# Two graph-attention layers and a feature-product attention: part of the row gathers staged during the softmax, longer hand-over distances in the first gather, rings for z

## The chip, the cores and the metric

One core of a Trainium2 chip. The metric is the device time of one execution, in microseconds (us). The engines: PE is TensorE (matmuls, transposes), DVE is VectorE, ACT is ScalarE, POOL is GpSimd, SP is SyncE. DMAs are issued from the queues of SP, ACT and POOL.

## What is computed

The kernel computes one layer of a graph network on 6250 nodes with 256 features and 200,000 edges, whose targets are sorted. Of the reference, what matters here is the graph part. It is run twice, the first time with two heads (layer a below) and the second with one (layer b):

```
z  = x @ W
e  = leaky(el[src] + er[dst])           # el, er: z times two small vectors
ex = exp(e - segment_max(e, dst)[dst])
s  = segment_sum(ex, dst)
out = segment_sum(z[src] * ex / s[dst], dst) + b
```

Beside it stand a layer norm of x, an attention by products of features (qkv of each node tile, sums over all nodes of key products times values, then each query against them), and at the end a layer of eight experts.

## The kernel before, in words

Nodes are cut into 50 tiles of 128 rows. The edges are laid out as 1616 steps of 128 edges; the edges of one step all belong to one block of 128 target nodes. The program is a row of stages, each a block that all engines enter and leave together.

**First stage** (first_stage, line 160). The edge lists are loaded, and POOL fetches 26 tiles of them and then 50 rows of targets with indirect DMAs (lines 264, 269; the 50 in five groups of ten in two buffers). VectorE counts in each group (lines 444 and 445, four operations a group) and at the end forms the marks `ends`. Beside that ACT, PE and ACT again turn 50 node tiles into z (lines 540, 478, 545, 486, 549, 552), in two output buffers `zs`, which SP stores to the table `ztab` in DRAM (line 314). In SP's order the zeroing of the er tables (line 290 and the loop after it) and a store of all of x (line 308) stand ahead of the first z store.

**Softmax** (edge_softmax, line 583), in two blocks. In the first block (the lookup) POOL scatters er with 50 indirect DMAs (line 618). Then 101 units of 16 steps look up el: SP loads 512 KB of edge indices, the same for all partitions, into one of four buffers (line 657); VectorE makes a one-hot of them (line 726); ACT issues two loads of 4 KB (line 633); PE does 64 matmuls (lines 675, 678); VectorE reduces them (line 731). In the second block (the scans) VectorE runs segment scans, with small steps of PE and ACT between. POOL and the DMA engines have next to nothing to do in this block.

**Gathers** (gather_and_sum, line 910; gather_and_mix, line 1210). For each step POOL fetches 128 rows of z of 1 KB each with one indirect DMA into one of 16 buffers G (gather_rows, lines 878 to 907):

```
                gated(pool, "pool", s_gs, t * RING + HALF * (n // HALF + 1))
            ...
            pool.indirect_dma_start(G[n][:, :], None, ztab, bass.IndirectOffsetOnAxis(
                ap=idx[:, slot, first + n:first + n + 1], axis=0)).then_inc(s_row[n], 16)
```

So POOL is at most 16 steps ahead of ACT. ACT scales the rows by ex into GS (line 978; 1282 in layer b); PE multiplies by a one-hot of the targets into one of three PSUM buffers (two in layer b; line 1024; 1350); VectorE reads the block number of the step into a register and adds the result to that block of the accumulator `acc` (line 1117; 1426). Each eight steps VectorE makes the one-hots for eight (line 874). The order of each engine's work is written out by hand: a loop over 49 node tiles with 32 steps each, and at a fixed step n of the 32 an engine does a piece of the attention. In the first gather these pieces are, for each tile: xs (ACT, n = 4), its transpose (PE, 9), xT (ACT, 12), two projections (PE, 14 and 17) and their moves (VectorE, 15 and 18), squares and norms (VectorE, 19 and 20), the root (ACT, 23), its use (VectorE, 26 and 27), keys (30, 31), the eight feature products (VectorE, n % 4 == 1, line 157), their eight sums (PE, n % 4 == 3, line 1034) and 16 small sums (PE, 6, line 1042) that VectorE adds at 7 (line 1141). A `ch.link` is an operation after which VectorE waits for its own result. 48 more steps follow the loop, in the first gather after a piece that finishes the key sums. In the second gather the pieces are the query products and their transposes; VectorE divides once per tile (line 1406).

**Second projection** (second_projection, line 1445): z of the second layer from `acc`, tile by tile, with two output buffers; VectorE makes `z_xs` (lines 1489, 1493), PE turns and multiplies (1518, 1525), ACT copies (1544, 1549), VectorE takes el and er (1497). **Experts** (line 1653) is the last stage.

Of the kernel before, what the change touches and what calls it, by code (L numbers as in the profile page):

```python
# [5 lines left out]
ALU = mybir.AluOpType  # L6
# [6 lines left out]
P = 128  # L13
N, C = 6250, 256
E = 200000
NT = 50
# [20 lines left out]
UNITS = (STEPS + UA - 1) // UA  # L37
SLOTS = 4
# [5 lines left out]
MID = NT // 2  # L44

# [114 lines left out]
def first_stage(nc, sb, pb, sem, gated, ident, iota, acc, st, elr, ztab, qtab, xtab, mix, keep, D, T, bias, x, src, dst, W1, al1, ar1, b1, b2,  # L160
# [3 lines left out]
    with ctx:  # L164
# [10 lines left out]
        xs, xT, zs = t("xs", [P, 2, C]), t("xT", [P, 2, 2, P]), t("zs", [P, 2, C])  # L175
# [24 lines left out]
        J = T["ends"][:, 0:NG * P].rearrange("p (k e) -> p k e", e=P)  # L200
# [18 lines left out]
        s_zd = [sem(f"p_z_stored{u}") for u in range(2)]  # L219
# [3 lines left out]
        with nc.Block() as block:  # L223
# [49 lines left out]
            def _(sp):  # L273
# [15 lines left out]
                sp.wait_ge(s_zero, 1)  # L289
                sp.dma_start(D["er1"].rearrange("(p c) h -> p (c h)", c=COLS), zero[:, :]).then_inc(s_ez, 16)  # L290
                for h in range(2):
                    half = D["er2"][h * P * COLS // 2:(h + 1) * P * COLS // 2, :]
                    sp.dma_start(half.rearrange("(p c) h -> p (c h)", c=COLS // 2), zero[:, :]).then_inc(s_ez, 16)
# [12 lines left out]
                for n in range(parts):  # L306
                    sp.wait_ge(s_x[n], 32 if n == parts - 1 else 16)
                sp.dma_start(xtab[0:NT * P, :].rearrange("(k p) c -> p k c", p=P), X[:, :, :]).then_inc(s_x0, 16)
                sp.dma_start(qtab[TOK * P:(TOK + 1) * P, :], X[:, NT - 1, :]).then_inc(s_x0, 16)
                with sp.Fori(0, PAIRS) as i:  # L310
                    for u in range(2):

                        sp.wait_ge(s_zc, i * 2 + (u + 3))
                        sp.dma_start(ztab[bass.ds(i * (2 * P) + u * P, P), :], zs[:, u, :]).then_inc(s_zd[u], 16)
                sp.wait_ge(s_wb, 32)
                sp.wait_ge(s_dz, 4 * 16)
                sp.wait_ge(s_x0, 32)
                for u in range(2):
                    sp.wait_ge(s_zd[u], PAIRS * 16)

            @block.vector
            def _(dve):
# [97 lines left out]
                ch.inc(dve.tensor_scalar(T["first_dst"][:, :], dst_rows[:, 0:1], float(N - 1), None, ALU.min))  # L420
                for k in range(JS):
# [10 lines left out]

                dve.wait_ge(s_bias, 5 * 16)
# [6 lines left out]
                for g in range(NT // NG):  # L440
                    cut = slice(g * NG, g * NG + NG)
                    dve.wait_ge(s_gr[g % 2], 16 * NG * (g // 2 + 1))
                    for op, to in ((ALU.is_lt, less), (ALU.is_equal, equal)):
                        ch.link(dve.tensor_tensor(J, GR[g % 2][:, :, :], bcast(T["node"][:, cut], P), op))
                        ch.link(dve.tensor_reduce(to[:, cut], J, AX_X, ALU.add))
                    dve.sem_inc(s_u, 1)
# [7 lines left out]
                ch.link(dve.tensor_tensor(T["ends"][:, :], dx[:, 2:2 + COLS], dx[:, 1:1 + COLS], ALU.not_equal))  # L454
                ch.link(dve.tensor_scalar(T["ends"][:, :], T["ends"][:, :], -BIG, None, ALU.mult))
                ch.link(dve.tensor_reduce(T["chain"][:, 1:2], T["ends"][:, :], AX_X, ALU.add))
# [3 lines left out]
            def _(pe):  # L460
                pe.wait_ge(s_id, 4)
                pe.sem_inc(s_t, 2)
                pe.sem_inc(s_elr, 2)
                pe.sem_inc(s_zc, 2)
# [16 lines left out]
                def project(j, u):  # L481
                    pe.wait_ge(s_xt, j + 1)
                    gated(pe, "pe", s_elr, j + 1)
                    gated(pe, "pe", s_zc, j + 1)
# [4 lines left out]
                def pairs(first, last_):  # L489
                    with pe.Fori(first, last_) as i:  # L490
                        for u in range(2):
                            turn(i * 2 + (u + 1), 1 - u)
                            project(i * 2 + u, u)
# [24 lines left out]
            def _(act):  # L518
# [19 lines left out]
                def normalised(j, u):  # L538
                    gated(act, "act", s_t, j + 1)
                    act.activation(xs[:, u, :], X[:, bass.ds(j, 1), :].rearrange("p a c -> p (a c)"), ACT.Identity,  # L540
                                   scale=rs[:, bass.ds(j, 1)], bias=shift[:, bass.ds(j, 1)]).then_inc(s_xs, 1)

                def transposed(j, u):
                    act.wait_ge(s_t, j + 3)
                    act.copy(xT[:, u, :, :], pT[u][:, :, :]).then_inc(s_xt, 1)

                def z_out(j, pair, u):
                    act.wait_ge(s_z, j + 1)
                    act.copy(elr[:, bass.ds(j, 1), :].rearrange("p a c -> p (a c)"), pZ[u][:, C:C + 4]).then_inc(s_elr, 1)
                    if pair is not None:  # L550
                        act.wait_ge(s_zd[u], pair * 16)
                    act.copy(zs[:, u, :], pZ[u][:, 0:C]).then_inc(s_zc, 1)

                normalised(0, 0)
                normalised(1, 1)
# [1396 lines left out]
```

## Time and profile before

| | us |
|---|---|
| median of three runs (lowest, highest) | 6188.66 (6186.13, 6193.89) |
| the profiled execution, its own time | 6194.51 |
| its span, first to last instruction | 6192.8 |
| first stage | 0 to 183.4 |
| softmax a: lookup, scans | 183.4 to 505.3, to 587.5 |
| first gather: start, 49 tiles, last 48 steps | to 610.6, to 2584, to 2647 |
| second projection | to 2757.6 |
| softmax b: lookup, scans | to 2981, to 3026 |
| second gather | to 5063 |
| experts | to 6192.8 |

Rows of a timeline give the start in us, the duration, the engine, the line and operation, the shapes, and in brackets the idle time of that engine before it with what released it. The mean granted clock of PE over the span is 0.937.

### The profile page before, as it was taken

Reading aid. Unit: us, or ns where it says so; the run is one execution under the profiler, and the core shown is the slowest. Engines: PE = TensorE matmul, PEld = TensorE weight load, DVE = VectorE, ACT = ScalarE, POOL = GpSimd, SP = SyncE. Lnnn points to the kernel's source line nnn. Section 1 sums busy time; section 2 is a strip of 40 time slices with the busy share of each in tenths; the row PEclk is TensorE's granted clock in tenths of the full one; section 3 lists DMA queues with packets and bytes.
Section 4 is the critical chain, followed back from the end, with each engine's and each line's share of the span. In section 5 each row is a group of like instructions: output and inputs, shape, how many; then the busy total and the mean of one; then the engine's idle time right before and its main releaser. Section 6 shows DMA issues by size and latency. Waiting matters only on the chain. (4 is left out here: it accounts for less than half of the span.)

```text
span 6192.8 us, 139785 instructions
## 1 busy us (share of the span) xinstructions
PE 5052.3 (82%) x33189; PEld 3603.0 (58%) x33189; DVE 3648.0 (59%) x7430; ACT 2807.0 (45%) x6867; POOL 3294.8 (53%) x3539
## 2 busy tenths in 40 slices
PE   5794777777787777759588888888888879999999
PEld 3693444434444444338466666666566648888888
DVE  5788677676766767648766556665555644222222
ACT  4001555555555555520255555555555534444443
POOL 4401777777777777712377777777777740000000
PEclk8896999999999999989799999999999979999999
DMA  6651333333333333338333433333333350000000
GB/s 214 142 182 65 105 110 109 110 111 111 110 109 110 110 110 110 108 73 274 109 115 114 115 113 114 115 114 114 115 115 113 114 156 5 7 5 7 5 7 6
DMA packets 291871, 627.78 MB, mean 101 GB/s; under 512 B 80805, under 2 KB 159267, under 8 KB 291688
## 3 DMA queue, kind: packets, MB, share of 16 engines
q0 software_dynamic: 160832, 428.90, 24.3%
q1 hardware_dynamic: 116660, 195.13, 9.6%
q10 hardware_dynamic: 14328, 3.14, 0.7%
q8 instruction: 23, 0.38, 0.0%
q14 instruction: 28, 0.23, 0.0%
HBM read 582.03 MB, written 44.88 MB: 101 GB/s over the span
## 5 line engine op out<-in xcount | busy, mean ns | idle before, releaser
L890 POOL DMA_INDIRECT g_row<-ztab,g_idx x1616 | 1544.6, 956 | 487.3 <-issue 428.0
L890 POOL DMA_INDIRECT w_row<-ztab,w_idx x1616 | 1531.1, 947 | 486.5 <-issue 428.6
L1350 PE MATMUL w_ps<-w_scaled,w_onehot 128*128 128x257 f32 x3232 | 1128.2, 441 | 348.6 <-ACT w_scaled L1282 232.9
L978 ACT ACTIVATE g_scaled<-g_row,ex 128x128 f32<-128x128 f32 x3232 | 1086.4, 393 | 663.7 <-DMA g_row<-ztab,g_idx 634.3
L1282 ACT ACTIVATE w_scaled<-w_row,ex 128x256 f32<-128x256 f32 x1616 | 812.9, 508 | 861.0 <-DMA w_row<-ztab,w_idx 856.4
L1024 PE MATMUL g_ps<-g_scaled,g_onehot 128*128 128x258 f32 x3232 | 1012.9, 427 | 213.8 <-DVE acc L1117 100.4
L1426 DVE TENSOR_TENSOR acc<-acc,w_ps 128x257 f32 x1616 | 682.2, 422 | 762.9 <-PE w_ps L1350 678.4
L1024 PEld LDWEIGHTS g_ps<-g_scaled,g_onehot 128*128 128x128 f32 x3232 | 594.3, 203 | 779.4 <-ACT g_scaled L978 437.1
L1117 DVE TENSOR_TENSOR acc<-acc,g_ps 128x258 f32 x1616 | 683.7, 423 | 564.5 <-PE g_ps L1024 377.7
L1350 PEld LDWEIGHTS w_ps<-w_scaled,w_onehot 128*128 128x128 f32 x3232 | 531.3, 203 | 676.6 <-ACT w_scaled L1282 541.9
L1034 PE MATMUL g_pK<-g_KF,g_vpad 128*33 128x512 f32 (+2 forms) x800 | 458.1, 658 | 217.8 <-DVE g_KF L157 216.3
L1729 DVE SCALAR_TENSOR_TENSOR acc<-f_pY,f_wt,acc 128x256 f32 (+1 forms) x392 | 172.1, 480 | 787.1 <-PE f_pY L1880 786.7
L1805 ACT ACTIVATE f_h<-f_pH,f_add,f_mul 128x256 f32<-128x256 f32 (+1 forms) x800 | 404.7, 557 | 465.6 <-PE f_pH L1859 464.9
L1337 PEld LDWEIGHTS w_qY<-KVS,w_QT 128*128 128x128 f32 x3136 | 397.8, 191 | 25.3 <-ACT w_QT L1302 12.7
L1337 PE MATMUL w_qY<-KVS,w_QT 128*128 128x33 f32 x3136 | 385.4, 267 | 0.0
L1859 PE MATMUL f_pH<-f_h,f_w 128*128 128x256 f32 (+1 forms) x1600 | 375.2, 377 | 2.9 <-ACT f_h L1805 2.3
L1859 PE MATMUL f_pH<-f_xT,f_w 128*128 128x256 f32 (+1 forms) x1600 | 375.0, 378 | 0.9 <-issue 0.9
L1880 PE MATMUL f_pY<-f_wo,f_h 128*128 128x256 f32 x1568 | 373.8, 381 | 0.4 <-ACT f_h L1805 0.4
L1859 PEld LDWEIGHTS f_pH<-f_xT,f_w 128*128 128x128 f32 x1600 | 302.3, 191 | 42.0 <-issue 1.2
L1859 PEld LDWEIGHTS f_pH<-f_h,f_w 128*128 128x128 f32 x1600 | 296.0, 190 | 46.8 <-issue 9.4
L1880 PEld LDWEIGHTS f_pY<-f_wo,f_h 128*128 128x128 f32 x1568 | 293.4, 190 | 46.6 <-issue 9.0
L1323 PE MATMUL w_qT<-ident,w_QF 128*128 128x128 f32 x1764 | 285.7, 287 | 9.8 <-DVE w_QF L157 9.2
(432 smaller groups left out, 6389.7 us busy)
## 6 DMA issues: line engine op xcount, KB each, us to landing
l_loa<-src_lo_d SPq DMA_DIRECT2D x101, 512.0 KB
l_lob<-src_lo_d SPq DMA_DIRECT2D x101, 512.0 KB
g_row<-ztab,g_idx POOLq DMA_INDIRECT x1616
w_row<-ztab,w_idx POOLq DMA_INDIRECT x1616
xtab<-acc SPq DMA_DIRECT2D x1, 6400.0 KB, 22.4
ztab<-zs SPq DMA_DIRECT2D x50, 128.0 KB, 1.8
g_x<-xtab SPq DMA_DIRECT2D x50, 128.0 KB
ztab<-z_zs SPq DMA_DIRECT2D x50, 128.0 KB
```

The costliest lines, as they stand in the source:

```text
L890: pool.indirect_dma_start(G[n][:, :], None, ztab, bass.IndirectOffsetOnAxis(ap=idx[:, slot, first + n:first + n + 1], axis=0)).then_inc(s_ ...
L978: ins = act.activation(GS[:, m, h * w:h * w + w], G[m][:, h * w:h * w + w], ACT.Copy, scale=T["ex"][:, bass.ds(at + n, 1), h])
L1024: pe.matmul(ps[n % NB][:, :], OH[:, m, :], GS[:, m, :], start=True, stop=True).then_inc(s_mm, 1)
L1034: pe.matmul(pK[h % BANKS][0:rows, :], values, KF[:, h % KEPT * MAIN:(h % KEPT + 1) * MAIN], start=False, stop=False, skip_group_check=True ...
L1117: dve.tensor_tensor(to, to, ps[n % NB][:, :], ALU.add).then_inc(s_add, 1)
L1282: act.activation(GS[:, m, 0:C], G[m][:, :], ACT.Copy, scale=T["ex"][:, bass.ds(at + n, 1), 0]).then_inc(s_gs, 1)
L1337: mm = pe.matmul(flat[:, h * V1:(h + nh) * V1], QT[:, g % 3, c % 4, :], rhs, start=False, stop=c == CH - 1, skip_group_check=True)
L1350: pe.matmul(ps[n % NB][:, :], OH[:, m, :], GS[:, m, :], start=True, stop=True).then_inc(s_mm, 1)
L1426: dve.tensor_tensor(to, to, ps[n % NB][:, :], ALU.add).then_inc(s_add, 1)
L1805: ins = act.activation(h[:, e % 2, c, 0:tiles * P], p[e % 2][:, c, 0:tiles * P], ACT.Relu, bias=add[:, layer, k:k + 1], scale=mul[:, layer ...
L1859: mm = pe.matmul(p[e % 2][:, m, 0:tiles * P], w[:, e, c, m * P:m * P + P], h_of(c), start=c == 0, stop=c == 1)
L1880: mm = pe.matmul(pY[e % 2][:, u, :], h2[:, e % 2, c, u * P:u * P + P], wo[:, e, c, :], start=c == 0, stop=c == 1)
```

## The change

- Three steps of each 16 (n = 3, 9, 15) of layer a and one (n = 15) of layer b are no longer gathered by POOL in the gather. During the softmax POOL gathers those rows, 303 and 101 steps, in chunks of eight into six slots of `acc`; each chunk is stored in DRAM, in the lookup from ACT's queue at set units (a: unit 29 + 25k/8, b: unit 41 + 6k), in the scans from SP's. 27 of 38 chunks (a) and 9 of 13 (b) are gathered in the lookup, the rest in the scans. In the gathers SP loads these rows with plain DMAs into the same buffers G.
- In the first gather the pieces of the attention are moved to other steps: xs to 18 of the tile before and its transpose to 25, xT to 4, projections 6 and 11, their moves 7 and 12, squares 14 and 15, the root 30, its use 27 and 28, the key sums to n % 4 == 1 of four steps later (the last one into the next tile), the small sums 19 and their add 20.
- z goes through a ring of 6 buffers in the first stage and of 10 in the second projection; those loops and the softmax's ACT loop are written out. In the first stage the er zeroing and the store of x (in five parts) stand between z stores, two of the five counts and `ends` are done earlier.

```diff
@@ constants @@
+ZS = 6
+CHUNK = 8
+CHUNKS = 6
+AHEAD = {"a": ((3, 9, 15), 29, 25, 27), "b": ((15,), 41, 48, 9)}
+def staged_steps(L):
+    return [t * 16 + n for t in range(TURNS) for n in AHEAD[L][0]]
@@ first_stage, SyncE @@
-                sp.wait_ge(s_zero, 1)
-                sp.dma_start(D["er1"].rearrange("(p c) h -> p (c h)", c=COLS), zero[:, :]).then_inc(s_ez, 16)
...
-                sp.dma_start(xtab[0:NT * P, :].rearrange("(k p) c -> p k c", p=P), X[:, :, :]).then_inc(s_x0, 16)
...
-                with sp.Fori(0, PAIRS) as i:
...
+                for j in range(NT):
+                    sp.wait_ge(s_zc, j + 1)
+                    sp.dma_start(ztab[j * P:(j + 1) * P, :], zs[j % ZS]).then_inc(s_zd[j % ZS], 16)
+                    if j == 3:
...
+                        sp.dma_start(D["er1"].rearrange("(p c) h -> p (c h)", c=COLS), zero[:, :]).then_inc(s_ez, 16)
+                    if j in (7, 11):
...
+                    if j in range(19, 19 + 6 * parts, 6):
...
@@ first_stage, VectorE @@
+                count(0, J[0])
                 for k in range(JS):
...
+                count(1, J[0])
+                ch.link(dve.tensor_tensor(T["ends"][:, :], dx[:, 2:2 + COLS], dx[:, 1:1 + COLS], ALU.not_equal))
...
-                for g in range(NT // NG):
...
+                for g in range(2, NT // NG):
+                    count(g, J[1])
@@ edge_softmax @@
+        def gather_ahead(pool, numbers):
+            for k in numbers:
+                if k >= CHUNKS:
+                    pool.wait_ge(s_away[k % CHUNKS], k // CHUNKS * 16)
+                for j, at in enumerate(chunks[k]):
+                    pool.indirect_dma_start(acc[:, k % CHUNKS * CHUNK + j, 0:C], None, ztab, bass.IndirectOffsetOnAxis(
+                        ap=T["src_of"][:, at:at + 1], axis=0)).then_inc(s_ahead[k % CHUNKS], 16)
+        def store_rows(eng, k):
+            size, at = len(chunks[k]), k % CHUNKS * CHUNK
+            eng.wait_ge(s_ahead[k % CHUNKS], (k // CHUNKS * CHUNK + size) * 16)
+            eng.dma_start(D["rows" + L][k * CHUNK * P:(k * CHUNK + size) * P, :].rearrange("(j p) c -> p j c", p=P),
+                          acc[:, at:at + size, 0:C]).then_inc(s_away[k % CHUNKS], 16)
...
+                    gather_ahead(pool, range(first))
                     pool.wait_ge(s_tab, 16)
...
+                    away = {begin + pace * k // 8: k for k in range(first)}
+                    for u in range(UNITS):
+                        load_far(u)
+                        if u in away:
+                            store_rows(act, away[u])
+                    for u, k in away.items():
+                        if u >= UNITS:
+                            store_rows(act, k)
...
+                @block.gpsimd
+                def _(pool):
+                    gather_ahead(pool, range(first, len(chunks)))
+                @block.sync
+                def _(sp):
+                    for k in range(first, len(chunks)):
+                        store_rows(sp, k)
...
@@ gather_rows @@
-            pool.indirect_dma_start(G[n][:, :], None, ztab, bass.IndirectOffsetOnAxis(
+            if n not in AHEAD[L][0]:
+                pool.indirect_dma_start(G[n][:, :], None, ztab, bass.IndirectOffsetOnAxis(
...
+def load_rows(sp, gated, rows, G, s_gs, s_row, i, n, L):
+    places = AHEAD[L][0]
+    each = 2 * len(places)
+    at = bass.ds(i * (each * P) + (n // RING * len(places) + places.index(n % RING)) * P, P)
+    gated(sp, "sp", s_gs, i * ROUND + (n + 1))
+    sp.dma_start(G[n % RING][:, :], rows[at, :]).then_inc(s_row[n % RING], 16)
@@ gather_and_sum, steps n at which each hand-over stands @@
-                        if n == 12:
-                            act.wait_ge(s_t, i + 2)
+                            act.wait_ge(s_t, i + 1)
...
-                        if n == 23:
+                        if n == 30:
                             act.wait_ge(s_n2, i + 1)
...
-                    if n % 4 == 3:
-                        key_sums(i, n // 4)
+                    if n % 4 == 1 and n > 1:
+                        key_sums(i, n // 4 - 1)
+                    if n == 19:
...
                         side_sums()
...
@@ second_projection @@
-                with sp.Fori(0, PAIRS) as i:
...
+                for j in range(NT):
+                    sp.wait_ge(s_zc, j + 1)
+                    sp.dma_start(ztab[j * P:(j + 1) * P, :], zs[:, j % Z2, :]).then_inc(s_zd[j % Z2], 16)
```

## Rows read from the trace of the kernel before

**Rows 1.** Windows: from:to, length, busy us and count per engine, PEclk, DMA share, GB/s
```profile
300.00:505.00 205.00, 203.12 (x4448) 200.39 (x4444) 173.53 (x140) 0.00 (x0) 0.00 (x0) 1.00 0.51 180
505.30:587.50 82.20, 15.71 (x64) 10.24 (x64) 66.37 (x59) 11.42 (x11) 0.01 (x1) 0.53 0.00 0
610.60:2584.00 1973.40, 1566.80 (x5191) 816.45 (x5189) 1388.31 (x3183) 1093.58 (x3259) 1498.34 (x1604) 0.94 0.38 110
2647.00:2757.60 110.60, 65.95 (x300) 44.38 (x300) 55.94 (x211) 36.18 (x100) 0.00 (x0) 0.92 0.19 64
2828.00:2981.00 153.00, 138.81 (x5056) 134.20 (x5056) 130.59 (x159) 0.00 (x0) 0.20 (x1) 0.99 0.79 270
5003.00:5063.60 60.60, 49.74 (x92) 21.57 (x90) 25.50 (x56) 22.28 (x45) 39.86 (x43) 0.56 0.39 94
```

**Rows 2.** Line 890 on POOL, first gather, 1500 to 2500: duration min/median/max, first, last start
```profile
L890 POOL DMA_INDIRECT g_row<-ztab,g_idx x792: 942/946/1485, 1499.6 to 2499.7; - x198
```

**Rows 3.** DVE timeline, first gather: line 1124, once per tile, of tiles 2, 4, 5, 6
```profile
650.32 0.35 DVE L1124 TENSOR_SCALAR g_vpad<-g_qkv,mask 128x256 f32<-128x256 f32 x1
...
733.30 0.37 DVE L1124 TENSOR_SCALAR g_vpad<-g_qkv,mask 128x256 f32<-128x256 f32 x1
...
773.34 0.38 DVE L1124 TENSOR_SCALAR g_vpad<-g_qkv,mask 128x256 f32<-128x256 f32 x1
...
811.74 0.38 DVE L1124 TENSOR_SCALAR g_vpad<-g_qkv,mask 128x256 f32<-128x256 f32 x1
```

**Rows 4.** ACT timeline, second tile: the copy of xT, idle before it in brackets
```profile
662.63 0.37 ACT L993 COPY g_xT<-g_pQ 128x256 f32<-128x256 f32 x1 [9.85 <-PE g_pQ L1064]
```

**Rows 5.** Window of the second tile, columns as in rows 1
```profile
650.30:692.10 41.80, 33.88 (x106) 17.57 (x106) 28.24 (x66) 20.65 (x67) 30.69 (x33) 0.88 0.37 107
```

**Rows 6.** DVE timeline of the second tile: adds to acc, idle before them in brackets
```profile
651.76 0.42 DVE L1117 TENSOR_TENSOR acc<-acc,g_ps 128x258 f32 x1 [0.95 <-DVE g_vpad L1126]
...
660.50 0.42 DVE L1117 TENSOR_TENSOR acc<-acc,g_ps 128x258 f32 x1 [1.94 <-PE g_ps L1024]
...
666.84 0.42 DVE L1117 TENSOR_TENSOR acc<-acc,g_ps 128x258 f32 x1 [0.33 <-PE g_ps L1024]
...
675.37 0.42 DVE L1117 TENSOR_TENSOR acc<-acc,g_ps 128x258 f32 x1 [0.78 <-PE g_ps L1024]
...
677.38 0.42 DVE L1117 TENSOR_TENSOR acc<-acc,g_ps 128x258 f32 x1 [0.57 <-PE g_ps L1024]
...
685.04 0.42 DVE L1117 TENSOR_TENSOR acc<-acc,g_ps 128x258 f32 x1 [0.90 <-DVE g_nrm L1160]
```

**Rows 7.** Line 618 on POOL, er scatter: alone, then beside VectorE's one-hots
```profile
L618 POOL DMA_INDIRECT er<-elr,first_edge x16: 982/982/1024, 184.2 to 203.6; - x16
...
L618 POOL DMA_INDIRECT er<-elr,first_edge x29: 982/986/1462, 211.5 to 251.1; - x29
```

**Rows 8.** Line 726 on DVE: the one-hot of each unit, layer a
```profile
L726 DVE TENSOR_SCALAR l_picka<-l_loa,l_owna x101: 743/744/887, 204.3 to 499.3; 128x2048 bf16<-128x2048 bf16 x101
```

**Rows 9.** DMA issues: the store of 50 tiles, KB, us to landing
```profile
xtab<-acc SPq DMA_DIRECT2D x1, 6400.0 KB, 22.4
```

**Rows 10.** DVE timeline, second gather: line 1406, once per tile, tiles 1, 5, 25
```profile
3075.34 0.20 DVE L1406 RECIPROCAL w_rec<-w_qY 128x8 f32<-128x8 f32 x1
...
3227.65 0.20 DVE L1406 RECIPROCAL w_rec<-w_qY 128x8 f32<-128x8 f32 x1
...
4030.54 0.20 DVE L1406 RECIPROCAL w_rec<-w_qY 128x8 f32<-128x8 f32 x1
```

**Rows 11.** Line 1117 on DVE in the last 48 steps of the first gather
```profile
L1117 DVE TENSOR_TENSOR acc<-acc,g_ps x48: 409/424/425, 2605.1 to 2646.7; 128x258 f32 x48
```

**Rows 12.** Waits, second projection: us in total, times, longest
```profile
DVE elr L1497 <- ACT z_zs L1549: 23.2, 27, 2.0
```

**Rows 13.** Waits, first stage: us in total, times, longest
```profile
POOL ex L269 <- DVEq L446: 25.1, 1, 25.1
DVE src_of L425 <- PE e_pp L503: 17.2, 1, 17.2
```

More of the change, by code:

```diff
@@ L489, in pairs @@
                 def pairs(first, last_):
[L490 to L493, printed above, removed]
+                    for j in range(2 * first, 2 * last_):
+                        turn(j + 1, (j + 1) % 2)
+                        project(j, j % 2)
                 turn(0, 0)
@@ L536, in _ @@
                 roots(1, 0, K)
[L538 to L545, printed above, removed]
@@ L547, in z_out @@
-                def z_out(j, pair, u):
-                    act.wait_ge(s_z, j + 1)
[L549 to L555, printed above, removed]
-                transposed(0, 0)
-                for u in range(2):
-                    transposed(u + 1, 1 - u)
-                    normalised(u + 2, u)
-                    z_out(u, None, u)
@@ L561, in pairs, with normalised @@
-                def pairs(first, last_):
-                    with act.Fori(first, last_) as i:
-                        for u in range(2):
-                            transposed(i * 2 + (u + 1), 1 - u)
-                            normalised(i * 2 + (u + 2), u)
-                            z_out(i * 2 + u, i, u)
-                pairs(1, K // 2 - 1)
+                def normalised(j):
+                    if j >= 2:
+                        act.wait_ge(s_t, j - 1)
+                    act.activation(xs[:, j % 2, :], X[:, j, :], ACT.Identity, scale=rs[:, j:j + 1], bias=shift[:, j:j + 1]).then_inc(s_xs, 1)
@@ L569, in _ @@
+                normalised(0)
+                normalised(1)
+                transposed(0)
+                def pairs(first, last_):
+                    for j in range(2 * first, 2 * last_):
+                        transposed(j + 1)
+                        normalised(j + 2)
+                        z_out(j)
+                pairs(0, K // 2 - 1)
                 roots(2, K, NT)
@@ L593, in edge_softmax @@
         er_dram = D["er%d" % H]
+        s_ahead, s_away = [S(*[f"l_{name}{n}" for n in range(CHUNKS)]) for name in ("ahead", "away")]
+        steps = staged_steps(L)
+        chunks = [steps[k:k + CHUNK] for k in range(0, len(steps), CHUNK)]
+        _, begin, pace, first = AHEAD[L]
+        def gather_ahead(pool, numbers):
[10 more added lines that the diff above has]
+                          acc[:, at:at + size, 0:C]).then_inc(s_away[k % CHUNKS], 16)
         c1 = ExitStack()
@@ L1260, in _ @@
                     sp.dma_start(q[:, :], qtab[bass.ds(i * P + P, P), :]).then_inc(s_ql, 16)
+                    load(i + 1, 15)
                     sp.wait_ge(s_res, i + 2)
                     sp.dma_start(xtab[bass.ds(i * P, P), :], res[:, :]).then_inc(s_st, 16)
+                load(0, 15)
+                with sp.Fori(0, TOK) as i:
+                    tile(i)
+                for t in range(1, TAIL):
+                    load(TOK, t * RING + 15)
                 sp.wait_ge(s_st, 16 + TOK * 16)
```

300 lines of the change are left out of this document (164 added, 136 removed).

## Prediction

> **What bounds the kernel now.** I read the windows by stage first [rows 1]. The two gathers take two thirds of the time; PE has the largest busy share in each, but a busy PE is not a PE at its peak. The line of POOL's gathers shows one every 1000.1 / 791 = 1.264 us [rows 2], so 32 take 40.4 us, and the first gather's 49 tiles took 1973.4 / 49 = 40.27 us each [rows 1]. POOL sets this pace on average. It isn't alone: at the start, when POOL is 16 steps ahead, tiles 2 and 3 took (733.30 - 650.32) / 2 = 41.5 us, and a later one 38.4 [rows 3]. There the chain of hand-overs is the limit: ACT stands for 9.85 us at its copy of xT until PE, several steps behind, has made the transposes [rows 4]. So fewer gathers on POOL give little here unless these waits go too. In the second gather the chain alone needs (3227.65 - 3075.34) / 4 = 38.08 us, then POOL's pace of (4030.54 - 3227.65) / 20 = 40.14 takes over [rows 10].
>
> In the lookup of softmax a DVE and PE are busy and the 16 DMA engines have a share of 0.51; in that of b it is 0.79. In the scans of a (82.2 us) DMA and POOL are free [rows 1].
>
> **The change, part by part.**
>
> First gather. POOL has 26 instead of 32 gathers per tile, 26 x 1.264 = 32.9 us. What is late next is VectorE. Its floor for a tile: 28.24 us busy [rows 5]; before 12 of the adds the 0.33 us in which it gets the block number, for 9 steps with nothing else in them and 3 with a short piece, 3.96; after five links the wait and the register, 0.95 twice (values and their sum, the second taken as the first), 0.78, 0.57 and 0.90; after the copy of keys as after the squares' last operation, 0.57 [rows 6]. Sum 28.24 + 3.96 + 4.72 = 36.9 us. What the moved pieces take away are waits such as the 1.94 us for PE's small sums [rows 6] and ACT's 9.85. I looked whether each new distance is covered: a key sum now comes four steps after its product, while PE can be only three adds ahead of VectorE; the root at ACT's 30 is used at VectorE's 27, so ACT must be four steps ahead, which it is while POOL isn't the limit. The same instructions are issued, so no other cost. 49 x (40.27 - 36.9) = **-165**. Unknown is how much of the hand-overs is left: between 35.0 (if part of the register time hides) and 38.4, the fastest tile seen. SP's six plain loads per tile stand behind waits that ACT has passed when they matter, eight steps or more ahead of the row's use; cost nothing. If that cover is gone, each late row holds ACT for about one gather's 1.264 us at most, 6 x 1.264 = 7.6 us per tile, which would be the slower rival. The last 48 steps are at VectorE's pace already, (2646.7 - 2605.1) / 47 = 0.89 us each [rows 11]: 0.
>
> Lookup a. POOL starts its 216 gathers after the scatter, whose last instruction starts at 251.1 [rows 7]; some 70 us into the stage, with that instruction's end. Beside the one-hots a scatter took (251.1 - 211.5) / 28 = 1.414 us, alone (203.6 - 184.2) / 15 = 1.293 [rows 7]; scaled so, a gather takes 1.264 x 1.414 / 1.293 = 1.38, all 298 us. With 5 us (an estimate: a chunk's store takes 8 x 0.45, rows 9) for the last chunk the block lasts 373 us instead of 321.9: +51. That is one bound. The other is the DMA engines. The lookup's own loads need 0.51 of 251 us = 128; a gather needs 0.38 x 1.264 = 0.48 us [rows 1, 2], 104 in all; a stored step 22.4 / 50 = 0.45 [rows 9], 97 in all. If the shares add, 329 us after the scatter, +78. I take the middle, **+65**: both limits lie close, and where ACT waits for a chunk in order to store it, its loads of far rows queue behind, and PE waits for those. A unit takes (499.3 - 204.3) / 100 = 2.95 us [rows 8], so a chunk is stored each 9.2 us, while POOL fills one in 11: from about the 12th store on ACT waits, and the block goes at POOL's pace.
>
> By the Trainium skill ("DMA: Bandwidth & Descriptors", on issuing engines) DMAs of SP, ACT and POOL all run on the same 16 engines and interleave. By that sentence the adding of shares, +78, would be the right end.
>
> Scans a. 87 gathers x 1.264 = 110 us, and some 6 for the last landing and store, against 82.2 [rows 1]: **+33**. Nothing hides it; the bounds are +28 and +45 (with VectorE's copies in the way).
>
> Lookup and scans b. 72 gathers (99 us) end before the block does; no store is late. The DMA engines have 0.79 x 153 = 121 us and get 72 x (0.48 + 0.45) = 67 more, 188 in 153: +35 if the shares add, 0 if the engines can take more. I take **+30**. 29 gathers, 37 us and 6 behind them, fit in the 45 us of the scans: 0; without that cover 1.3 us each.
>
> Second gather. POOL: 30 x 1.254 = 37.6 us per tile, under the 38.08 of its chain, whose order isn't changed. 44 tiles x (40.14 - 38.2) = -85; the first four gain nothing. The last 48 steps took 60.6 us at POOL's pace [rows 1]; with POOL up to 16 steps ahead they come nearer to the 0.89 us of rows 11, which would be 43. I take -13 of 17. **-98** (bounds -70 and -105).
>
> Second projection. 110.6 us [rows 1], two tiles in about 3.8. VectorE waits 23.2 us for ACT's copy in the loop's turns [rows 12], and there are register gaps that written-out code doesn't have. The operations of a tile leave at least 1.2 us; 50 x 0.6 = **-30**, bounds -5 and -45.
>
> First stage. POOL waits 25.1 us for VectorE's first count, which itself comes late because VectorE stood 17.2 us for PE [rows 13]. The first count now lies in these 17.2 us and the groups follow sooner; the stage would end when ACT has copied the weights. ACT's stall on the z store goes, but it then waits for the roots, so its end moves little. **-17**, bounds 0 and -20. The moved DMAs of SP are as many and land before anyone asks; longer straight code may cost a few us of fetching, in the bounds.
>
> Sum: -165 + 65 + 33 + 30 - 98 - 30 - 17 = -182. The profiled execution took 6194.51 us: 6012.5. The median of the runs is 5.85 lower: **6007 us**.
>
> **The rivals.**
>
> *The hand-overs stay in part.* The first gather settles at 38.4 us per tile, its fastest tile [rows 3]. For it: one new wait per tile for PE, for instance the four matmuls of the projection at 6 between two key sums, is enough. Against: most removed waits are long. -182 + 49 x 1.5 = -108: 6080 us.
>
> *VectorE is faster than my floor and the staging cheap.* 35.0 us per tile and DMA engines that take both streams: -182 - 93 - 14 - 25: 5875 to 5915 us. For it: register time behind a long operation vanishes (no gap before an add behind a 0.68 us product).
>
> *Slower.* The chain of the first gather, once POOL is out of the way, runs at the 41.5 us of tiles 2 and 3 [rows 3], since the new places make new waits (VectorE's norms at 27 for ACT's root at 30, SP's row loads). Then 49 x (41.5 - 36.9) = 225 more: 6232 us. It decides from 36.9 + 182 / 49 = 40.6 us per tile on; below, the kernel is faster. Against it: ACT's wait of 9.85 us cannot come back, as the transpose is now a third of a tile earlier.
>
> *POOL is shut out by the one-hots.* If POOL stood still for each one-hot of 0.744 us in 2.95 [rows 8], a gather would take 1.264 / 0.748 = 1.69 us and lookup a 365 + 75 = 440, +118 instead of +65, and lookup b some 30 more: 6090 us. The scatter's 1.414 against 1.293 [rows 7] speaks against it, as it would have been 1.73. The Trainium skill ("SBUF — State Buffer", two separate sides) has this as an exclusive lock that a VectorE operation in a two-port mode holds for its whole length; the trace doesn't show the full length.
>
> **How the numbers follow.** Forecast, with its own range of 5950 to 6055: 0.53. Hand-overs in part: 0.18. Cheaper: 0.16. POOL shut out: 0.05. Slower: 0.06; the last 0.02 is near no change, which is within 0.2% (12 us), about what a measurement of this kernel can tell. So faster 0.92, same 0.02, slower 0.06. The range of 5905 to 6100 holds the forecast, the in-part case, the shut-out and the upper half of the cheaper one; outside are the rest of that and the slower one.
>
> **What the profile of the changed kernel would show.** Line 1124's place once per tile at 36.9 us; POOL then waits for ACT in most turns; no long stand of ACT at xT. Lookup a near 387 us with a DMA share over 0.9 and PE waiting for far rows in its last third; scans a 115 us with POOL's gathers to the end. Second gather tiles at 38.2 us from start to end. Lookup b 30 us longer. The prediction is wrong if the first gather's tiles are over 38.4 us, or if the lookups grow by more than 80 us together with the DMA share below 0.8.

## The result and the profile after

The changed kernel takes 6232.1 us (median of four runs, 6227.2 to 6234.8), the kernel before 6191.3 beside it (6186.1 to 6194.0). The ratio is 1.0068, with a 95% interval of 1.0054 to 1.0081: slower by 0.7%, where 6007 us and "faster" were forecast. The profiled execution spans 6228.7 us, 35.9 more than the span before. By stage (both columns cut at the same instructions: the store of the terms, the first scan, POOL's first copy of indices, the first and last add to `acc`):

| stage | before | after | difference | forecast |
|---|---|---|---|---|
| first stage | 183.5 | 161.4 | -22 | -17 |
| lookup a | 322.3 | 371.3 | +49 | +65 |
| scans a | 81.7 | 151.0 | +69 | +33 |
| first gather, first to last add | 2036.4 | 2057.6 | +21 | -165 |
| second projection | 111.6 | 88.6 | -23 | -30 |
| lookup b | 223.7 | 272.9 | +49 | +30 |
| scans b | 44.3 | 61.3 | +17 | 0 |
| second gather, first to last add | 2018.0 | 1895.7 | -122 | -98 |
| starts of the gathers, experts | 1171.3 | 1168.9 | -2 | 0 |
| sum | 6192.8 | 6228.7 | +36 | -182 |

One line carries most of it: the first gather was to be 165 us shorter and is 21 longer. First the windows of the profile after (from:to, length, busy us and count of PE, PEld, DVE, ACT, POOL, then PE's granted clock, DMA share, GB/s): part of lookup a, scans a, the 49 tiles, the second projection, lookup b, and the tiles of the second gather.

```profile
300.00:505.00 205.00, 178.16 (x3699) 174.64 (x3697) 144.65 (x117) 0.00 (x0) 158.35 (x154) 0.95 0.97 341
532.70:683.70 151.00, 16.31 (x64) 10.57 (x64) 66.35 (x58) 11.34 (x11) 115.95 (x88) 0.50 0.49 151
706.70:2703.30 1996.60, 1677.74 (x5194) 880.16 (x5192) 1389.11 (x3185) 978.12 (x3278) 1220.75 (x1324) 0.88 0.38 109
2766.00:2853.00 87.00, 62.41 (x300) 44.42 (x300) 53.29 (x210) 34.87 (x100) 0.00 (x0) 0.90 0.26 82
2853.00:3125.80 272.80, 189.35 (x6465) 182.28 (x6465) 177.14 (x226) 0.04 (x1) 130.90 (x123) 0.87 0.88 270
3236.00:5038.60 1802.60, 1506.27 (x8641) 1188.90 (x8640) 1158.60 (x2354) 983.82 (x2159) 1369.44 (x1484) 0.98 0.42 122
```

Against [rows 1], POOL's busy time in the first gather fell from 1498 to 1221 us as planned, and the work of PE is the same (some 5190 matmuls); but PE is busy 1678 us instead of 1567, and its mean granted clock fell from 0.94 to 0.88. That is the trace of what went wrong. Scans a last 151 us with VectorE as busy as before (66 us) and POOL busy for 116. The DMA share of lookup a rose from 0.51 to 0.97.

The tiles, read as in [rows 3] by the line that makes the masked values once per tile (now line 1215; start of the first and of the fiftieth):

```profile
L1215 DVE TENSOR_SCALAR g_vpad<-g_qkv,mask x50: 345/347/407, 710.4 to 2703.3; 128x256 f32<-128x256 f32 x50
```

(2703.3 - 710.4) / 49 = 40.67 us each, where 36.9 was forecast. Who waits, 1000 to 2000 us (us in total, times, longest), first two lines of the kernel before, then four of the changed one:

```profile
ACT g_scaled L978 <- DMA g_row<-ztab,g_idx: 371.5, 677, 1.1
PE g_ps L1024 <- DVE acc L1117: 32.5, 56, 1.3
```

```profile
ACT g_scaled L1051 <- PE g_ps L1099: 506.5, 97, 8.6
PE g_ps L1099 <- DVE acc L1208: 105.4, 136, 1.9
DVE acc L1208 <- PE g_ps L1099: 194.6, 234, 3.5
POOL g_row L939 <- ACT g_scaled L1051: 208.1, 49, 5.2
```

ACT no longer waits for rows and POOL waits for ACT, as forecast; the stand (the engine idle, waiting) for the transpose [rows 4] is gone too. But PE waits for VectorE's adds three times as long as before (105.4 us instead of 32.5), and VectorE waits for PE for up to 3.5 us at a time. One tile of PE's timeline shows where, and VectorE's beside it:

```profile
1540.91 0.70 PE L1099 MATMUL g_ps<-g_scaled,g_onehot 128*128 128x258 f32 x2 [0.23 <-DVE acc L1208]
1543.53 1.21 PE L1099 MATMUL g_ps<-g_scaled,g_onehot 128*128 128x258 f32 x2 [1.91 <-DVE acc L1208]
1544.54 3.08 PE L1117 MATMUL g_pQ<-g_KF,g_vpad 128*66 128x64 f32 x16
1547.55 2.09 PE L1099 MATMUL g_ps<-g_scaled,g_onehot 128*128 128x258 f32 x4
```

```profile
1540.21 0.43 DVE L1208 TENSOR_TENSOR acc<-acc,g_ps 128x258 f32 x1 [0.77 <-PE g_ps L1099]
1540.55 0.68 DVE L1245 TENSOR_REDUCE g_nrm<-g_sqk 128x16 f32<-128x512 f32 x1
...
1541.58 1.23 DVE L922 TENSOR_TENSOR g_onehot<-g_numbers,dst_of 128x1024 f32<-128x1024 f32 x1
1542.72 0.17 DVE L923 TENSOR_SCALAR g_scaled<-ex 128x16 f32 x1
1542.80 0.98 DVE L1208 TENSOR_TENSOR acc<-acc,g_ps 128x258 f32 x2
...
1549.03 0.42 DVE L1208 TENSOR_TENSOR acc<-acc,g_ps 128x258 f32 x1 [3.53 <-PE g_ps L1099]
```

At step 15 VectorE makes the sums of squares and the norms, and right behind them stand the one-hots of step 16: no add for 2.2 us. PE has three PSUM buffers, runs dry and stands 1.91 us. The windows around it:

```profile
1541.00:1543.00 2.00, 0.61 (x2) 0.21 (x2) 1.93 (x6) 2.00 (x9) 1.47 (x2) 1.00 0.68 180
1543.00:1545.00 2.00, 1.47 (x6) 1.08 (x6) 1.61 (x4) 0.60 (x3) 1.62 (x2) 0.64 0.49 100
1545.00:1547.00 2.00, 2.00 (x12) 1.27 (x12) 0.42 (x1) 0.00 (x0) 1.39 (x3) 0.50 0.52 168
1547.00:1549.00 2.00, 2.00 (x8) 1.44 (x8) 0.00 (x0) 0.00 (x0) 1.70 (x2) 0.50 0.41 121
1549.00:1551.00 2.00, 2.00 (x6) 0.91 (x5) 1.72 (x4) 0.00 (x0) 1.39 (x3) 0.65 0.28 80
```

Behind the stand the granted clock goes to 0.50, the lower of its two levels (1.2 instead of 2.4 GHz), and the 16 small sums, placed at 19, run there: 3.08 us, and VectorE waits 3.53 us for the step behind them. The kernel before has such falls too, but at other places: its clock over the gather is 0.94, and its 16 small sums took 1.99 us in the median tile, against 3.09 here.

### The profile page after: what moved, and what is told of

Its sections match the earlier page's. It is cut to its first block and busy times, and to the rows that moved or that the text cites. A ratio compares the mean times of both kernels' runs of the same rounds, so it can differ in the third digit from the quotient of the medians.

```text
span 6228.7 us, 139140 instructions
## 1 busy us (share of the span) xinstructions
PE 5075.4 (81%) x33193; PEld 3682.0 (59%) x33193; DVE 3649.6 (59%) x7430; ACT 2622.6 (42%) x6868; POOL 3366.4 (54%) x3539
## 5 line engine op out<-in xcount | busy, mean ns | idle before, releaser
L939 POOL DMA_INDIRECT g_row<-ztab,g_idx x1313 | 1247.2, 950 | 807.8 <-ACT g_scaled L1051 414.9
L939 POOL DMA_INDIRECT w_row<-ztab,w_idx x1515 | 1435.0, 947 | 459.5 <-issue 422.0
L1051 ACT ACTIVATE g_scaled<-g_row,ex 128x128 f32<-128x128 f32 x3232 | 981.4, 388 | 1056.4 <-PE g_ps L1099 1051.1
L1099 PE MATMUL g_ps<-g_scaled,g_onehot 128*128 128x258 f32 x3232 | 1099.5, 452 | 338.4 <-DVE acc L1208 216.6
L1452 PE MATMUL w_ps<-w_scaled,w_onehot 128*128 128x257 f32 x3232 | 1054.0, 424 | 337.8 <-DVE acc L1528 197.3
L1384 ACT ACTIVATE w_scaled<-w_row,ex 128x256 f32<-128x256 f32 x1616 | 749.6, 504 | 278.9 <-DMA w_row<-ztab,w_idx 273.1
L621 POOL DMA_INDIRECT acc<-ztab,src_of x404 | 460.9, 1141 | 239.0 <-issue 122.2
L1404 ACT COPY w_QT<-w_qT 128x512 f32<-128x512 f32 x441 | 256.6, 582 | 409.5 <-PE w_qT L1425 407.0
L1109 PE MATMUL g_pK<-g_KF,g_vpad 128*66 128x512 f32 (+2 forms) x700 | 384.8, 634 | 3.3 <-DVEq L1218 2.9
```

What stands on the lines that cost most here:

```text
L621: pool.indirect_dma_start(acc[:, k % CHUNKS * CHUNK + j, 0:C], None, ztab, bass.IndirectOffsetOnAxis(ap=T["src_of"][:, at:at + 1], axis=0) ...
L1051: ins = act.activation(GS[:, m, h * w:h * w + w], G[m][:, h * w:h * w + w], ACT.Copy, scale=T["ex"][:, bass.ds(at + n, 1), h])
L1099: pe.matmul(ps[n % NB][:, :], OH[:, m, :], GS[:, m, :], start=True, stop=True).then_inc(s_mm, 1)
L1384: act.activation(GS[:, m, 0:C], G[m][:, :], ACT.Copy, scale=T["ex"][:, bass.ds(at + n, 1), 0]).then_inc(s_gs, 1)
L1452: pe.matmul(ps[n % NB][:, :], OH[:, m, :], GS[:, m, :], start=True, stop=True).then_inc(s_mm, 1)
```

## The experiments

Each kernel ran beside the kernel before; the ratios are to that. A "clock" is PE's mean granted clock in the first gather. "Adds" is the time from the first to the last add of the first gather, and a tile's time is read from the masked values, as above.

**Which half of the change costs.** Three kernels take back the staging of layer a, the new steps, or both (for the old steps, the text of `gather_and_sum` before, with SyncE's row loads added). Layer b's staging and the z rings stay in all three.

```diff
-AHEAD = {"a": ((3, 9, 15), 29, 25, 27), "b": ((15,), 41, 48, 9)}
+AHEAD = {"a": ((), 29, 25, 0), "b": ((15,), 41, 48, 9)}
```

> The changed kernel, but layer a stages nothing: POOL gathers all 32 rows of a tile again; the new steps of the first gather, the staging of layer b and the z rings stay. Softmax a then takes its 404 us again instead of 522. Theory 'order' (the new steps are the fault: VectorE's squares, norms and one-hots follow one another at steps 14 to 16, PE stands and comes back at half clock just for the small sums): a tile stays at 40.7 us or more, since POOL's 40.4 is no longer the limit alone; total 6110 to 6130. Theory 'pool' (the new steps are fine, only something of the staging costs: SP's plain loads, the DMA traffic): a tile at POOL's 40.3, total 6095 or less.

6119.8 us, ratio 0.9885 (0.9868 to 0.9901). The adds span 2059.5 us, 40.71 per tile, clock 0.88; with three of 16 staged it was 2057.6. Taking six of 32 gathers off POOL was worth 2 us in this order, and staging them cost 116 in the softmax. "Order" holds.

> The changed kernel with the first gather's pieces at the steps of before; all staging and the z rings stay. Theory 'order': the old order runs better once POOL is out of the way, near its fastest tile of before, 38.4 us; total 6232 - 49 x 2.3 = 6120. Theory 'chain' (PE and VectorE need near 40.7 us for a tile in either order, and POOL's 40.3 was never far above it): 40 to 41.5 us per tile, total 6200 to 6270.

6180.2 us, ratio 0.9978 (0.9968 to 0.9988): between the two expectations. Adds 2011.0 us, 39.76 per tile, clock 0.96. In the old order the staging gives 25 us of the gather. The new steps are worse than the old ones by 47 us, though most hand-overs in them are longer.

> Only layer b's staging and the z rings of the change: no staging in a, and the old steps. Both theories: first stage -22, second projection -23, lookup and scans b +67, second gather -125 against before, first gather as before: 6191 - 103 = 6088. It separates the parts: if the total is above 6110, the parts don't add.

6090.9 us, ratio 0.9838 (0.9822 to 0.9854). That is what the stages' differences give (6088 was expected): z rings and layer b's staging together are worth some 100 us, and layer a's part of the change costs 141. Within layer a the two halves don't add: the new steps alone cost 29 us (6119.8 - 6090.9), the staging alone 89 (6180.2 - 6090.9).

**The place of two pieces.** The norms at 18 instead of 15 (line 1245), and the small sums at 22 with their add at 23:

```diff
-                    if n == 15:
+                    if n == 18:
                         ch.link(dve.tensor_reduce(flat, ...
...
-                    if n == 19:
+                    if n == 22:
                         gated(pe, "pe", s_kf, i * 9 + 11)
...
-                    if n == 20:
+                    if n == 23:
                         dve.wait_ge(s_side, i + 2)
```

> The changed kernel with two pieces of the first gather at other steps: VectorE's sum of squares and norms at 18 instead of 15 (no longer right ahead of the one-hots of 16), PE's small sums at 22 instead of 19 and their add at 23 instead of 20. Theory 'order': PE no longer stands 5 us at this place, the small sums take 2.0 us instead of 3.1, the granted clock of the gather rises from 0.88 to 0.93 or more and a tile takes 38 to 39 us; total 6120 to 6150. Theory 'chain': the wait turns up elsewhere, a tile at 40.5 or more, total 6220 to 6240.

6115.9 us, ratio 0.9874 (0.9858 to 0.9891). Adds 1946.8, 38.37 per tile, clock 0.96, as "order" has it. Then each move alone:

> The changed kernel with only VectorE's sum of squares and norms moved, from step 15 to 18; the small sums stay at 19. Both moves together gave a first gather of 1946.8 us instead of 2057.6. Theory 'stand': what counts is that PE isn't left standing ahead of the one-hots, so that the clock doesn't fall; this move alone gives most: first gather 1960 to 1990 us, granted clock 0.94 or more, total 6130 to 6160. Theory 'sums': what counts is that the small sums don't stand right behind the one-hots; this move alone gives little: 2030 or more, total above 6200.

6071.6 us, ratio 0.9811 (0.9795 to 0.9828). Adds 1902.0, 37.48 per tile, clock 0.95: further down than either expectation. One piece of VectorE's, moved by three steps, takes 156 us off the gather. The same place in this kernel, in windows and in PE's timeline:

```profile
1513.00:1515.00 2.00, 1.16 (x4) 0.58 (x5) 1.86 (x5) 1.99 (x7) 1.55 (x2) 1.00 0.60 197
1515.00:1517.00 2.00, 2.00 (x19) 1.36 (x17) 1.76 (x5) 0.14 (x1) 1.53 (x2) 1.00 0.37 96
```

```profile
1514.53 0.70 PE L1099 MATMUL g_ps<-g_scaled,g_onehot 128*128 128x258 f32 x2 [0.84 <-ACT g_scaled L1051]
1515.07 1.99 PE L1117 MATMUL g_pQ<-g_KF,g_vpad 128*66 128x64 f32 x16
```

PE stands 0.84 us, the clock stays at 1.00 and the same 16 matmuls take 1.99 us.

> The changed kernel with only PE's small sums moved from step 19 to 22 and their add from 20 to 23; norms stay at 15. Theory 'stand': PE still stands, the clock still falls at the same place and hits other matmuls: clock 0.88 to 0.90, first gather 2030 to 2050, total 6205 to 6225. Theory 'sums': most of the 111 us come from this move: first gather below 1990, total below 6165.

6179.0 us, ratio 0.9983 (0.9973 to 0.9992). Adds 2010.7, 39.68 per tile: better by 47 us, outside both expectations (2030 to 2050, and below 1990). The moves don't add (156 and 47 alone, 111 together); with the norms at 18, the sums are better left at 19, by 45 us. In sums22_only the stand of up to 1.9 us is still there, but the small sums take 1.99 us again and the clock is 0.94 instead of 0.88, so here too the gain goes with the clock. Why the same move costs 45 us once the norms are at 18 was not tested.

**Is it the clock?** The kernels so far change the stand and the clock together. This one keeps VectorE's order as in the changed kernel and gives PE more to do:

```diff
+                        if n == 18:
+                            gated(pe, "pe", s_qv, i * 2 + 4)
+                            for c in range(4):
+                                pe.matmul(pQ[:, C:2 * C], ident[:, :], wqkv[:, 0, 0:C], start=True, stop=True, skip_group_check=True)
```

> The changed kernel (norms at 15, sums at 19) with four more matmuls of 128x256 on PE behind its step 18, where it stands 1.9 us for VectorE; they go to an unused half of pQ and nothing reads them. Theory 'clock': the stand costs by the half clock that follows it, which hits the small sums; with PE kept at work (some 1.5 us) the clock stays up, and a tile gets faster although PE has more to do: clock of the gather 0.92 or more, adds of the first gather 1920 to 2000 us, total 6095 to 6175. Theory 'bunching': VectorE's pieces in a row cost by themselves, whatever PE's clock: the adds span 2050 to 2100, total 6225 to 6275.

6112.2 us, ratio 0.9864 (0.9848 to 0.9881). Adds 1939.7, 38.28 per tile: four matmuls that nobody reads make each tile 2.4 us shorter. A window and PE's timeline (line 1155 is the filler):

```profile
1530.00:1532.00 2.00, 1.84 (x11) 1.15 (x10) 1.86 (x6) 1.05 (x5) 1.39 (x3) 1.00 0.33 102
```

```profile
1528.37 0.70 PE L1099 MATMUL g_ps<-g_scaled,g_onehot 128*128 128x258 f32 x2 [0.23 <-DVE acc L1212]
1528.90 1.89 PE L1155 MATMUL g_pQ<-wqkv,ident 128*128 128x256 f32 x8
1530.95 0.70 PE L1099 MATMUL g_ps<-g_scaled,g_onehot 128*128 128x258 f32 x2 [0.16 <-issue]
1531.49 1.99 PE L1117 MATMUL g_pQ<-g_KF,g_vpad 128*66 128x64 f32 x16
```

VectorE's norms and one-hots stand in a row here as before. With PE at work beside them the clock stays at 1.00, the small sums take 1.99 us and the wait of 3.53 us is gone. So the clock's fall, and not the row of pieces itself, makes 118 of the 156 us that moving the norms gave. The other 38 were not taken apart; the filler's own 1.89 us on PE and what the row costs by itself are both in them.

**What sets 37.5 us.** With the norms at 18 one fall per tile is left, at the tile's turn, where VectorE makes the keys and one-hots of steps 30 to 32. The fillers there (two behind step 31, one behind step 0) add a product with zeros to a bank that only PE uses:

```diff
+                        if n in (31, 0):
+                            for c in range(2 if n else 1):
+                                pe.matmul(pK[0][0:2 * V1, 0:C], vpad[:, 0, 0:2 * V1], wqkv[:, 0, 0:C], start=False, stop=False, skip_group_check=True)
```

> The changed kernel with the norms at 18, and three more matmuls of 128x256 on PE (two behind its step 31, one behind step 0) where it stands 1.3 and 0.8 us for VectorE and the half clock follows; they add products with zeros. Theory 'VectorE's floor' (36.9 us by the prediction's sum): a tile stays at 36.9 to 37.5, adds of the first gather 1870 to 1905, total 6040 to 6075. Theory 'second fall': the clock's fall costs 2 to 3 us of each tile here too: 34.5 to 36 us per tile, adds 1760 to 1830, total 5930 to 6000. If the fillers only delay PE, the adds span 1910 to 1950.

6056.1 us, ratio 0.9773 (0.9757 to 0.979). Adds 1881.5, 37.06 per tile. The window of the gather from 1000 to 2000 us:

```profile
1000.00:2000.00 1000.00, 859.90 (x3018) 437.36 (x3018) 762.17 (x1752) 544.19 (x1807) 671.10 (x728) 1.00 0.42 120
```

The clock is 1.00 throughout, and the tile only 0.4 us shorter, so "second fall" fails: the fall at the tile's turn costs little. VectorE's waits for PE go from 114.1 to 98.2 us in these 1000. The tile's length is near the 36.9 us of the prediction's sum, as "VectorE's floor" has it. But those 98.2 us are still 3.6 of each tile, in waits of up to 0.9 us, so this run doesn't show that VectorE alone sets the 37.06.

**Staging less.** Both moves, one step of 16 in layer a, and all chunks in the lookups:

```diff
+AHEAD = {"a": ((15,), 26, 30, 13), "b": ((15,), 33, 40, 13)}
```

> Both moves, and the staging cut: one step of 16 in layer a instead of three (13 chunks), and all chunks of both layers in the lookup, none beside the scans. If POOL's gathers beside the scans are held by the scans and the lookup has room for 101 of them: scans a 82 us instead of 151, lookup a 325 to 335 instead of 370, scans b 45 instead of 66, lookup b 270 to 290; first gather 1945 to 1960, as POOL's 30 gathers take 37.6 us per tile; total 6116 - 115 to 6116 - 90 = 6000 to 6025. If instead the staged lookup costs by its transfers alone, whatever their number, lookup a stays above 345 and the total above 6030.

6009.7 us, ratio 0.9714 (0.9698 to 0.973). Lookup a 332.8, scans a 82.2, lookup b 287.0, scans b 44.3, adds 1944.3, each within 1 us of what was expected. So 101 steps cost lookup a 10 us where 216 cost 49, and the scans lose nothing when POOL is quiet. What they lost is seen in the changed kernel, POOL and then VectorE:

```profile
533.30 3.83 POOL L621 DMA_INDIRECT acc<-ztab,src_of  x1 [11.86 <-POOLq L650]
537.44 3.41 POOL L621 DMA_INDIRECT acc<-ztab,src_of  x1 [0.31 <-issue]
541.16 0.95 POOL L621 DMA_INDIRECT acc<-ztab,src_of  x1 [0.31 <-issue]
...
547.41 3.74 POOL L621 DMA_INDIRECT acc<-ztab,src_of  x1 [0.30 <-issue]
```

```profile
532.69 3.69 DVE L849 TENSOR_TENSOR_SCAN l_P10a<-same,l_inita,l_erca 128x1664 f32<-128x1664 f32 x1 [0.53 <-PEq L650]
536.41 3.69 DVE L849 TENSOR_TENSOR_SCAN l_P11a<-same,l_inita,l_erca 128x1664 f32<-128x1664 f32 x1
...
546.77 3.62 DVE L863 TENSOR_TENSOR_SCAN m_Fa<-starts,l_P00a 128x1664 f32<-128x1664 f32 x1
```

A gather of 0.95 us that starts while a scan runs ends 0.75 us behind the scan's end (537.13 behind 536.38, 540.85 behind 540.10, 551.15 behind 550.39), and lasts 3.4 to 3.8 us here. Beside VectorE's other operations on 128x1664 elements, 1.89 us each, gathers took 1.5 to 1.7 us. VectorE's work of this block was done at 607 us; the last 54 gathers ran alone, at 1.25 us each, up to 675. The Trainium skill ("SBUF — State Buffer", two separate sides) has the exclusive lock also for a VectorE operation with two inputs in SBUF, against a GpSimd operation that reads SBUF. The scan reads marks and values, the gather its column of row numbers, and the trace agrees: it was held for the rest of the scan. The one-hots, which read one tensor, held the gathers much less: of the 216 in lookup a the median took 0.946 us, the longest 1.467.

> Both moves and no staging in a: 32 gathers per tile. Theory 'POOL's pace': 49 x 40.3 + last 48 steps = 2036 us of first gather as in the kernel before, total 6116 - 118 + 90 = 6088. If the moved order alone carried the gain, the first gather would be 1950 and the total near 6000.

6079.6 us, ratio 0.9822 (0.9805 to 0.9838). Adds 2027.7, 40.06 per tile. That is nearer to POOL's 40.3 us than to the 38.4 of the moved order with staging. POOL's pace is the limit as soon as the order isn't, so both parts are needed: the moves alone give 32 us, the staging alone 2, and the staging on top of the moves 81 (2027.7 to 1946.8).

> The version that the runs so far point to: norms at 18, small sums left at 19, one step of 16 staged in each layer and only in the lookups. With norms at 18 alone the adds of the first gather span 1902 us, and POOL's 30 gathers take 37.6 us per tile, 49 x 37.6 + 60 = 1902: the two limits lie together, so 1902 to 1915. Against the version with sums at 22 (total 6010, adds 1944) that is 29 to 42 us less: 5965 to 5985. If the two limits together cost more than either (each waits for the other in turn), the adds span 1925 or more and the total is above 5990.

5983.2 us, ratio 0.9661 (0.9645 to 0.9677). Adds 1909.3, 37.63 per tile, as expected; the total is at the expectation's upper end by lookup b's 291.9.

**What the lookups pay for.** Far rows are the two loads of 4 KB that ACT issues for each unit. First layer b's chunks gathered and thrown away, with ACT still waiting for each chunk; POOL then fetches all 32 rows of a tile in the second gather again:

```diff
             eng.wait_ge(s_ahead[k % CHUNKS], (k // CHUNKS * CHUNK + size) * 16)
+            if L == "b":
+                return
```

> The changed kernel, but layer b's chunks are gathered in the softmax and never stored, and POOL gathers all 32 rows of a tile again in the second gather (so the work of layer b's staging is done twice or thrown away). Lookup b took 224 us before and 273 with 72 gathers and 9 stores. Theory 'transfers add': gathers and stores cost by their bytes, half each: lookup b 245 to 250. Theory 'stores': PE's waits of 66 us for far rows come from ACT, which waits for a chunk before it stores it and loads the next far rows only then: lookup b near 230. Theory 'gathers': POOL's rows of 1 KB cost the DMA engines more than their bytes: above 260. Second gather 2018 us as before.

Lookup b 231.3 us (total 6323.1 us in one run, second gather 2022.1), as "stores" has it. The 72 gathers cost 8 us, the nine stores beside them 42. PE's waits for far rows in lookup b (us in total, times), first of the changed kernel, then of this one:

```profile
  DMA l_farb<-far: 65.9, 10
```

```profile
  DMA l_farb<-far: 26.8, 2
```

ACT waits for each chunk in both kernels, so it is the stores that made the far rows late, and not the waits, which that theory had named. The 26.8 us left stand at the stage's start, where PE waits as long in the kernel before (26.2).

Then the stores on POOL's queue, each behind the gathers of the next chunk, in place of ACT's:

```diff
+                if k - 1 in numbers and k <= first:
+                    store_rows(pool, k - 1)
+            if numbers and numbers[-1] == first - 1:
+                store_rows(pool, first - 1)
...
-                    away = {begin + pace * k // 8: k for k in range(first)}
+                    away = {}
```

> The version norms18_one_of_16, but the chunks' stores are issued by POOL, each behind the next chunk's gathers, instead of by ACT between its loads of far rows. There lookup a took 333.9 and lookup b 291.9 us (322.3 and 223.7 before). Theory 'order in ACT's queue': far rows no longer stand behind a 1 MB store, PE's waits for far rows go, lookup a 323 to 328, lookup b 235 to 255, total 5983 - 40 to 5983 - 60 = 5925 to 5945. Theory 'bytes': the same transfers share the same engines whoever issues them, lookup b 280 to 295, total 5975 to 5990.

5951.3 us, ratio 0.9603 (0.9587 to 0.9619), the fastest of all. Lookup a 322.0 us, what it took with nothing staged; lookup b 269.3, between the two expectations. PE's waits in lookup b of this kernel, for the one-hots and for far rows:

```profile
  DVE l_pickb L767: 150.0, 147
  DMA l_farb<-far: 26.2, 2
```

In norms18_one_of_16 it was 76.2 us for one-hots and 63.0 for far rows. VectorE's own waits for the indices of which it makes the one-hots (line 767) went from 17.7 us there to 72.9; in the kernel before they were 13.6. So both theories had a part. The far rows of 4 KB stood behind 1 MB stores in ACT's queue: moving the stores gave 12 us in lookup a and 23 in b. What is left of b's cost, 269.3 - 223.7 = 46 us for 101 steps, comes through the one-hots, which wait for their 512 KB loads; the DMA share of lookup b is 0.95 now and was 0.83 before. That the stores' and gathers' bytes delay these loads is argued from the shares. The Trainium skill ("DMA: Bandwidth & Descriptors", queues, rings and completion order) has a ring of its own for ACT's queue on each of the 16 engines, consumed in order; that the far rows came in time once the stores had left ACT's queue agrees.

## Why the prediction was wrong

- **First gather (forecast -165, came +21): the step that failed.** What failed is "I looked whether each new distance is covered". The check went over semaphores, who is ready before whom, and the waits it looked at are indeed gone from the trace. It did not lay VectorE's pieces of one tile end to end and ask how long PE goes without an add: norms at 15 and one-hots at 16, 2.2 us, with three PSUM buffers. Nor did it take PE's clock as something that a stand changes, though [rows 5] showed 0.88 in one tile. These two made 156 of the 186 us missed; the rest is the distance of 1902 from the forecast's 1871. A tile over 38.4 us was the prediction's own sign of being wrong; it took 40.67.
- **The sum of 36.9 us** came near what this order allows, 37.06 at the full clock and 37.48 with the norms at 18. That it is VectorE's own floor isn't shown, and part of the agreement is luck: 5.88 us of it (0.33 twelve times, 0.78, 0.57 twice) are read from gaps that [rows 6] end on PE's `g_ps`, and the prediction took them for VectorE's own time.
- **The slower rival** gave 6232 us, which is what came, but by other means. Over the 49 tiles ACT waited for nothing but PE's `g_ps`, so SyncE's row loads never held it, and VectorE never stood for the root; the tile was 40.7 us, not 41.5, and the rest came mainly from the scans. The number is luck. That no long stand of ACT at xT comes back held.
- **POOL's relief.** "Fewer gathers on POOL give little here unless these waits go too" was right: 25 us in the old order, 2 in the new, 81 once norms and sums were moved.
- **Lookup a (+65, came +49)** was mis-sized by the taking of a middle. A gather took (519.2 - 229.9) / 215 = 1.346 us (1.38 forecast) and the block ended 13 us after the last: it went at POOL's pace, the lower bound of +51. POOL never waited for a chunk's store, and the adding of DMA shares, the higher bound, did not bind, though the share was 0.96 while the gathers ran.
- **Scans a (+33, came +69), scans b (0, came +17).** The price of a gather, 1.264 us, was carried from a gather phase into a place where VectorE runs scans; there a gather lasts up to 4.2. The 87 gathers of scans a took 142 us, from 533.3 to 675.4, instead of 110, outside the bounds of +28 and +45. The prediction weighed the lock against the one-hots, found it weak and dropped it, without asking which other VectorE work POOL would meet. The trace before has no gather beside a scan; for such an unseen pair the bounds should have reached higher.
- **Lookup b (+30, came +49)** is outside the bounds of 0 and +35. The added DMA work was near right (0.88 x 272.9 - 0.83 x 223.7 = 54 us, 67 forecast), but nothing stood in the sum for the order in ACT's queue, which cost 23 us with 101 steps.
- **Second gather (-98, came -122).** POOL's 37.6 us per tile was right: (5038.6 - 3236.2) / 48 = 37.55. The 38.08 taken from the first four tiles [rows 10] wasn't the chain's floor, as the same four now take 37.57; why they were slower before is open. The gain is outside the bounds of -70 and -105.
- **First stage (-17, came -22)** gained 2 us more than its bound of -20; **second projection (-30, came -23)** held within its bounds.

## What to carry to other kernels

When pieces are moved between steps, check two things beside the semaphores: how long the bound engine's pieces stand in a row, and what PE does meanwhile. Behind a stand of 1.9 us PE's clock fell and VectorE waited 3.5 us, and either a place three steps on or four matmuls that nobody reads took most of it back. Work moved "into idle time" has the price of its new neighbours: the same gather cost 1.25 us in one place and up to 4.5 in another, and a transfer put on a queue delays whatever small load is issued behind it.

## What was not expected of the hardware

- PE's granted clock fell to its lower level behind a stand of 1.91 us (with one of 0.23 ahead of it), and, with the norms at 18, behind two of 1.27 and 0.84 us one after the other; a single stand of 0.84 us in the same tile left it at 1.00. In the changed kernel the four windows of 2 us behind the stand show 0.64, 0.50, 0.50 and 0.65, with PE busy in nearly all of them.
- More work on PE made the kernel faster: four matmuls of 128x256 per tile, 118 us in all.
- A POOL gather that starts during a VectorE scan of 3.69 us ends 0.75 us behind the scan. One that started first (552.71, the scan at 552.99) took its usual 0.95 us.
- Open: why the small sums at 22 hurt with the norms at 18 (45 us). Not tried: more gathers staged together with the fillers, and layer b's stores in smaller pieces.
